# Regrouping key and query parts by transfers within SBUF, so that six of eight head pairs are stacked by one matmul

## Chip, cores and metric

The kernel runs on the 8 cores of one Trainium2 chip. All cores run the same program; two of them share one of four batch elements, each owning half of its 512 tokens. The metric is the device time of the slowest core, in microseconds, as the median of several runs.

## What is computed

The reference is a two-layer decoder on x (4 x 512 x 128). Each of six blocks is added to its input and normalised: a state-space block, a compressed memory, a quantised feed-forward, then in layer 1 causal self-attention, cross-attention to 32 context rows, and a mixture of eight experts. The change lies in the causal self-attention:

```python
def proj(W):
    return jnp.einsum('btc,oc->bto', x, W).reshape(b, t, h, hd).transpose(0, 2, 1, 3) * inv_sqrt_c
k = proj(W_key)
q = proj(W_query)
v = proj(W_value)
scores = jnp.einsum('bhqd,bhkd->bhqk', q, k) * hd ** (-0.5)
scores = jnp.where(causal, scores, -jnp.inf)
weight = jax.nn.softmax(scores, axis=-1)
out = jnp.einsum('bhqk,bhkd->bhqd', weight, v)
```

There are 16 heads of 8 channels, and the scores need nearly the accuracy of float32.

## The kernel before

The program is written by hand, engine by engine, with semaphores; each engine runs its list in order. SP issues the loads, PE the matmuls, ACT and DVE empty PSUM, POOL does small products. The order of PE's work around the change is written out (L1392 to L1454).

Keys (128 channels x 512 tokens) and queries (128 x 256 own tokens) are computed with channels on partitions. Each is split into three bf16 parts: ACT copies it to bf16 (`part[side][0]`, L580 and L582), DVE subtracts that from the product (L879, L882), ACT copies the rest to bf16 (`part[side][1]`, L585) and DVE forms the last part (L885). `side` is 0 for keys and 1 for queries. The semaphores are `part0` (two halves of the keys), `q_sb` (first count: part 0 of the queries), `part1[side]` and `part2[side]`.

A score in bf16 then needs six products of parts (`PRODUCTS`). A head has 8 channels, so the six are laid under one another as 48 rows, for two heads at partitions 0 to 47 and 64 to 111: a stack. There are eight pairs of heads, so eight key stacks and eight query stacks. PE makes a stack by three selection matmuls, one for each part, that add up in one bank (`stack_keys(p)`, L1287, and `stack_queries(g)`, L1296, with two pairs); ACT or DVE copies it to SBUF (`stack_k`, `stack_q`; ACT in order: L611 to L632).

The pairs are worked in four groups g of two pairs. For each group `scores(g, first, end)` (L1310) makes six score tiles in turn in three banks; DVE takes the row maxima of each (`row_maxima`, L890; L900 is the instruction) and splits them into three bf16 parts (L910 to L921). Tiles 0 and 1 need the group's first pair, 2 and 3 its second, 4 and 5 both (with 256 of the columns of each). PE's `maxima(g)` (L1331) transposes the parts, ACT copies them to `mT` (L600), and SP appends them to the query stacks by two transfers (L380), so that `turned_scores(n)` (L1347) gives scores less their maximum, with keys on partitions. ACT exponentiates these, POOL or DVE masks, and PE weighs the values (`weigh`, L1375). `turned_scores(0)` waits for the first two append transfers and for all eight key stacks.

`keep_warm(n, bank)` (L1047) issues n matmuls of ones whose result nobody reads, the fillers; their line is L1049. The constants of the selection (`sel_k`, `sel_q`) come with `pack_sel`, loaded at L370 behind `ya_ready`, well ahead of use. PE waits for that pack at L1392.

On SP the list is: loads, then `pack_att`, `pack_sel` and three loads of expert weights (L368 to L372), then the append transfers (L374 to L381), then the output.

The lines that name the order around the change are these:

```python
stack_keys(0)
pe.wait_ge(part2[1], 1)
stack_queries(0)
stack_keys(1)
scores(0, 0, 2)
stack_keys(2)
scores(0, 2, 4)
stack_queries(1)
scores(0, 4, 5)
stack_keys(3)
```

Of the kernel before, what the change touches and what calls it, by code (L numbers as in the profile page):

```python
# [6 lines left out]
ALU = mybir.AluOpType  # L7
# [3 lines left out]
BF16 = mybir.dt.bfloat16  # L11
I32 = mybir.dt.int32

B, T, D = 4, 512, 128
CORES = 8
SHARE = CORES // B
P = 128
NT = T // P
Q = T // SHARE
# [12 lines left out]
H, HD = 16, 8  # L32
NPAIR = H // 2
# [5 lines left out]
KEY_BANKS = (7, 4, 7, 4, 7, 4, 4, 7)  # L39
# [12 lines left out]
MAGIC = 1.5 * 2.0 ** 23  # L52
# [9 lines left out]
SMALL = 32  # L62
# [15 lines left out]
    "pack_lmask": ("lmask", "identb"),  # L78
    "pack_sel": ("tri_q", "live_k", "live_bits", "sel_k", "sel_q"),
}  # L80


def decoder(nc, a, shapes, out):
    with ExitStack() as ctx:
# [3 lines left out]
        def sem(name):  # L88
            return ctx.enter_context(nc.semaphore(name))
# [28 lines left out]
        views = {}  # L118
        for pack, members in PACKS.items():
            at = 0  # L120
            for n in members:
# [12 lines left out]
        w_k, w_q, w_v, w_p, k_bias = (views[n] for n in PACKS["pack_att"])  # L134
        c_q, c_bq, c_k, c_v, c_o, rows, hmask, vmask, wgate, before, ctx4 = (views[n] for n in PACKS["pack_cross"])
        lmask, identb = (views[n] for n in PACKS["pack_lmask"])
        tri_q, live_k, live_bits, sel_k, sel_q = (views[n] for n in PACKS["pack_sel"])
        xT = sb("xT", [P, T])
# [56 lines left out]
        part = [[token_mem(T + Q + i * T // 2, [T], BF16) for i in range(3)],  # L195
                [token_mem(T + Q + 3 * T // 2 + i * Q // 2, [Q], BF16) for i in range(3)]]
        stack_k = chan_mem(0, [NPAIR, T], BF16)
        stack_q = conv_mem(0, [NPAIR, Q], BF16)
# [37 lines left out]
        def tiles(t, n=P):  # L236
            return t.rearrange("p (a n) -> p a n", n=n)
# [57 lines left out]
        hq_magic = sem("hq_magic")  # L295
        hT_last = sem("hT_last")
        hT_ps = sem("hT_ps")
# [12 lines left out]
        mT_ps, mT_sb = sem("mT_ps"), sem("mT_sb")  # L310
        appended = sem("appended")
        st_ps, first_t0, exp_done = sem("st_ps"), sem("first_t0"), sem("exp_done")
# [46 lines left out]
        def _(sp):  # L359
# [11 lines left out]
            for e in range(0, SLICES, 3):  # L371
                sp.dma_start(experts[:, e:e + 3], a["w12"][:, e:e + 3]).then_inc(experts_loaded, 16)  # L372

            for g in range(QUADS):  # L374
# [319 lines left out]
        def _(dve):  # L694
# [169 lines left out]
            dve.wait_ge(hT_ps, NT)  # L864
            V.tensor_scalar(hqT[:, NT - 1], tiles(bank[7]), MAGIC, None, ALU.subtract).then_inc(hT_last, 1)
            for half in range(2):
# [175 lines left out]
        def _(pe):  # L1042
# [201 lines left out]
            for t in range(NT):  # L1244
                if t < NT - 1:
                    pe.wait_ge(hT_sb, t + 1)
                else:
                    pe.wait_ge(hT_last, 1)
                for c in range(FC):
                    last = mmul(bank[t // 2][:, t % 2 * P:(t % 2 + 1) * P], hqT[:, t, c], wdq[:, c], start=c == 0, stop=c == FC - 1)  # L1250
                last.then_inc(down_ps, 1)
# [35 lines left out]
            def stack_keys(p):  # L1287
                if KEY_BANKS[p] in KEY_BANKS[:p]:
                    pe.wait_ge(k_stacked, max(q for q in range(p) if KEY_BANKS[q] == KEY_BANKS[p]) + 1)
                for i in range(3):  # L1290
                    if p == 0:
                        pe.wait_ge((part0, part1[0], part2[0])[i], 2 if i == 0 else 1)
                    last = mmul(bank[KEY_BANKS[p]][:], sel_k[:, p, i], part[0][i][:], start=i == 0, stop=i == 2)  # L1293
                last.then_inc(k_ps, 1)

            def stack_queries(g):  # L1296

                if g >= 1:
                    pe.wait_ge(q_stacked, g)
                if g == 1:  # L1300
                    pe.wait_ge(q_sb, 2)
                for pr in range(2):
                    dst = bank[0][:, 0:Q] if (g, pr) == (0, 1) else bank[1][:, pr * Q:(pr + 1) * Q]
                    for i in range(3):
                        last = mmul(dst, sel_q[:, 2 * g + pr, i], part[1][i][:], start=i == 0, stop=i == 2)  # L1305
                    if (g, pr) == (0, 0):
                        last.then_inc(q_ps, 1)
                last.then_inc(q_ps, 1)
# [88 lines left out]
            stack_keys(1)  # L1397
            scores(0, 0, 2)
            stack_keys(2)
            scores(0, 2, 4)  # L1400
            stack_queries(1)
# [188 lines left out]
def shape_constants():  # L1590
# [21 lines left out]
    head = np.arange(P) // HD  # L1612
    sel = np.zeros((2, P, NPAIR, 3, P), f)
    for side in range(2):
        for p in range(NPAIR):
            for par in range(2):
                for g, product in enumerate(PRODUCTS):
                    for d in range(HD):
                        sel[side, (2 * p + par) * HD + d, p, product[side], 64 * par + g * HD + d] = 1.0
    k_bias = np.zeros((P, 1), f)  # L1620
    for par in range(2):
# [12 lines left out]
        "next8": (j == t - (P - COMP)).astype(f), "next32": (j == t - (P - CTX)).astype(f),  # L1634
        "sel_k": sel[0].astype(bf), "sel_q": sel[1].astype(bf), "k_bias": k_bias,
        "hmask": (head[:, None] == np.arange(H)[None, :]).astype(f),
        "vmask": (4 * np.arange(4)[None, :, None] + (np.arange(P) // CTX)[:, None, None] == head[None, None, :]).astype(f),
# [83 lines left out]
```

## Time and profile before

| What | Value |
|---|---|
| Median of 3 runs | 159.37 us (159.12 to 160.38) |
| The profiled execution: its time | 160.26 us |
| The profiled execution: span of its slowest core (core 2) | 158.4 us |
| Spans of the eight cores | 155.4 to 158.4 us |
| Busy share of the span: PE, DVE, ACT, POOL | 88%, 56%, 48%, 22% |
| Share of the chain that ended last: PE, DVE, DMA | 57%, 16%, 10% |

The span runs from the first to the last instruction of a core; what lies around it is 1.9 us here. PE, PEld, DVE, ACT, POOL and SP are the engines by the profile's names: TensorE's matmuls and its weight loads, VectorE, ScalarE, GpSimd and SyncE. Times inside are microseconds from the start of the span of core 2. In a timeline a row gives start, busy time, engine, line, operation, result and operands, count, and in brackets how long the engine was idle ahead of it and who ended that. Rows of like instructions that follow one another are merged.

### The profile page before, as it was taken

The numbers are of one execution on the slowest core, as the hardware profiler recorded it, in microseconds if no ns is written. First come the engines' busy times: TensorE is split into PE (matmuls) and PEld (weight loads), VectorE is DVE, ScalarE is ACT, GpSimd is POOL, SyncE is SP. The second block draws the span as 40 slices with busy tenths as digits, with TensorE's granted clock in tenths as the row PEclk, the third lists the DMA queues.
The fourth block names the chain that finished last, engine by engine and source line by source line (L and its number), as shares of the span: only waits on it lengthen the run. The fifth ranks groups of instructions, "written<-read, shape, count | busy, mean of one in ns | idle before, by whom it ended". The sixth has DMA issues, their size and how long they took to land.

```text
span 158.4 us, 3093 instructions; the slowest of 8 cores (155.4 to 158.4 us)
## 1 busy us (share of the span) xinstructions
PE 138.9 (88%) x1160; PEld 93.2 (59%) x1172; DVE 88.4 (56%) x305; ACT 75.9 (48%) x163; POOL 34.5 (22%) x53
## 2 busy tenths in 40 slices
PE   0399899999898899789999999998998999999970
PEld 0236446667573355464334355753566999999970
DVE  0055249965559997735997882535954652111251
ACT  3038875649601555365666588621372533333310
POOL 8100058015462000307402445002010000000011
PEclk9999999999999999999999999999999999999999
DMA  5299900029999900000000000000000000000000
GB/s 118 52 252 273 361 17 6 0 70 305 280 293 326 422 16 0 0 4 0 0 3 0 6 2 6 0 0 4 0 0 0 2 4 0 0 4 2 0 11 24
DMA packets 2873, 11.34 MB, mean 72 GB/s; under 512 B 473, under 2 KB 1321, under 8 KB 2346
## 3 DMA queue, kind: packets, MB, share of 16 engines
q1 hardware_dynamic: 2570, 10.88, 21.6%
q10 hardware_dynamic: 288, 0.26, 0.7%
q8 instruction: 9, 0.15, 0.4%
q14 instruction: 6, 0.05, 0.1%
HBM read 10.98 MB, written 0.13 MB: 70 GB/s over the span
## 4 chain that ended last, share of the span: by engine, by line
PE 57%; DVE 16%; DMA 10%; issue 6%; ACT 5%; POOL 2%; SPq 1%; POOLq 0%; DVEq 0%; ACTq 0%
PE bank L1545 10%; PE bank L1557 8%; DMA s_pack_ffn<-in_pack_ffn 6%; PE bank L1327 4%; DMA xT<-in_xT 3%; PE bank L1049 3%; PE bank L1293 3%; PE bank L1367 2%; PE bank L1388 2%; PE bank L1123 2%; PE bank L1305 2%; DVE hid_mem L853 2%; DVE x L716 2%; DVE stats L705 2%; PE bank L1125 2%
## 5 line engine op out<-in xcount | busy, mean ns | idle before, releaser
L405 POOL TENSOR_TENSOR rstd<-var,minus_half 128x2 f32<-128x2 f32 (+1 forms) x12 | 7.5, 624 | 73.4 <-DVE var L710 73.4
L457 ACT ACTIVATE level_mem<-bank 128x512 f32<-128x512 f32 (+2 forms) x30 | 12.7, 435 | 21.0 <-PE bank L1545 18.7
L1049 PE MATMUL bank<-warm 128*128 128x512 bf16 x77 | 20.3, 380 | 0.5 <-issue 0.3
L1545 PE MATMUL bank<-x5T,experts 128*128 128x128 f32 x144 | 19.1, 277 | 0.5 <-ACT x5T L457 0.5
L1557 PE MATMUL bank<-experts,level_mem 128*128 128x128 f32 x144 | 18.7, 275 | 0.0
L1545 PEld LDWEIGHTS bank<-x5T,experts 128*128 128x128 f32 x144 | 17.4, 192 | 0.6 <-issue 0.6
L900 DVE CUSTOM_DVE_ANT_0 level_mem<-bank,s_pack_sel 128x512 bf16<-128x512 f32 (+1 forms) x32 | 16.4, 553 | 2.4 <-PE bank L1327 2.3
L1557 PEld LDWEIGHTS bank<-experts,level_mem 128*128 128x128 f32 x144 | 17.4, 192 | 0.0
L1005 DVE SCALAR_TENSOR_TENSOR hq_mem<-bank,gates,hq_mem 128x128 f32<-128x128 f32 x16 | 5.6, 351 | 17.8 <-PE bank L1557 17.8
L1049 PEld LDWEIGHTS bank<-warm 128*128 128x128 bf16 x87 | 7.9, 98 | 8.2 <-issue 1.1
L1056 PE MATMUL bank<-xT,w_in 128*128 128x512 f32 x8 | 6.5, 989 | 6.5 <-DMA w_in<-in_w_in 6.5
L457 ACT ACTIVATE decay_mem<-bank 128x896 f32<-128x896 f32 (+1 forms) x12 | 9.7, 823 | 2.9 <-PE bank L1367 1.7
L733 DVE SCALAR_TENSOR_TENSOR conv_mem<-bank,s_pack_conv,conv_mem 128x511 f32<-128x511 f32 (+2 forms) x6 | 4.4, 747 | 9.6 <-ACT conv_mem L457 9.5
L412 POOL TENSOR_TENSOR decay_mem<-decay_mem,token_mem 128x512 f32<-128x512 f32 x4 | 5.6, 1415 | 18.0 <-ACT decay_mem L457 18.0
L1056 PEld LDWEIGHTS bank<-xT,w_in 128*128 128x128 f32 x8 | 2.5, 330 | 9.5 <-issue 9.5
L449 POOL TENSOR_TENSOR decay_mem<-decay_mem,s_pack_sel 128x384 int32<-128x384 int32 x5 | 5.0, 999 | 13.7 <-ACT decay_mem L457 13.7
L1327 PE MATMUL bank<-chan_mem,conv_mem 48*128 48x512 bf16 (+1 forms) x32 | 7.4, 329 | 0.6 <-issue 0.3
L705 DVE BATCH_NORM_STATS2 stats<-bank 128x6 f32<-128x128 f32 x12 | 3.2, 292 | 7.5 <-PE bank L1529 3.5
L457 ACT ACTIVATE chan_mem<-bank,s_pack_att 128x512 bf16<-128x512 f32 x8 | 5.5, 691 | 3.5 <-PE bank L1293 3.5
L1293 PE MATMUL bank<-token_mem,s_pack_sel 128*128 128x512 bf16 x22 | 6.1, 382 | 0.0
L1367 PE MATMUL bank<-conv_mem,chan_mem 51*128 51x64 bf16 (+3 forms) x64 | 5.8, 232 | 0.1
L716 DVE TENSOR_SCALAR x<-bank,mv,rstd 128x128 f32<-128x128 f32 x12 | 4.5, 405 | 1.3 <-POOL rstd L405 1.3
(249 smaller groups left out, 267.9 us busy)
## 6 DMA issues: line engine op xcount, KB each, us to landing
experts<-in_w SPq DMA_DIRECT2D x3, 1536.0 KB, 18.5
s_pack_sel<-in_pack_sel SPq DMA_DIRECT2D x1, 1712.0 KB, 10.6
s_pack_ffn<-in_pack_ffn SPq DMA_DIRECT2D x1, 768.0 KB, 9.3
s_pack_cross<-in_pack_cross SPq DMA_DIRECT2D x1, 748.0 KB, 11.2
s_pack_lev<-in_pack_lev SPq DMA_DIRECT2D x1, 576.0 KB, 5.6
s_pack_mem<-in_pack_mem SPq DMA_DIRECT2D x1, 576.0 KB, 12.0
s_pack_out<-in_pack_out SPq DMA_DIRECT2D x1, 384.0 KB, 9.8
s_pack_bc<-in_pack_bc SPq DMA_DIRECT2D x1, 320.0 KB, 4.4
```

The lines of the kernel that those rows point to most:

```text
L405: pool.tensor_tensor(rstd[:, k - 1, tt], var[:, k - 1, tt], minus_half[:, tt], ALU.pow).then_inc(rstd_ready[k - 1], 1)
L457: return nc.scalar.activation(out_, in_, func, **kw)
L705: last = V.bn_stats(stats[:, k - 1, t], source(t))
L716: V.tensor_scalar(dst[:, t], source(t), mv[:, k - 1, t, 0:1], rstd[:, k - 1, t:t + 1], ALU.subtract, ALU.mult).then_inc(x_ready[k - 1], 1)
L900: last = V.tensor_tensor_reduce(out=masked_scores[:, n % 4, lo:lo + keys], in0=dst[:, lo:lo + keys], in1=tri_q[:, T - keys:], scale=1.0, s ...
L1049: mmul(bank[free][:], warm[:, 0:P], warm[:], start=True, stop=True)
L1056: mmul(bank[c][:], w_in[:, c * P:(c + 1) * P], xT[:], start=True, stop=True).then_inc(xz_ready, 1)
L1293: last = mmul(bank[KEY_BANKS[p]][:], sel_k[:, p, i], part[0][i][:], start=i == 0, stop=i == 2)
L1327: last = mmul(dst[:, lo:lo + keys], stack_q[at(par), p, u * P:(u + 1) * P], stack_k[at(par), p, 0:keys], start=True, stop=True)
L1367: last = mmul(dst, stack_k[at(par, 3), n, t * P:(t + 1) * P], stack_q[at(par, 3), n, t * OWN:Q], start=True, stop=True)
L1545: last = mmul(dst[:, c * P:(c + 1) * P], experts[:, e, c * P:(c + 1) * P], x5T[:, u * P:(u + 1) * P], start=True, stop=True)
L1557: last = mmul(bank[DOWN_BANKS[u][e % 2]][:, 0:P], act_h[:, n % 4, c], experts[:, e, FF + c * P:FF + (c + 1) * P], start=c == 0, stop=c == ...
```

## The change

- The columns of the key and query weights are reordered on the host. The first 32 channels (pairs 0 and 1) stay. Of the other 96, position 32 + 3c + j gets channel 32 + 32j + c.
- SP gets six transfers within SBUF, behind the loads and ahead of the append transfers. Each takes rows 32 to 127 of one part (96 rows) and writes them as 32 rows of three column blocks: part i goes to rows 32i to 32i + 31. Afterwards block j holds, on 96 rows, all three parts of the 32 channels of pairs 2 + 2j and 3 + 2j. The targets lie in memory of `gact` (keys) and `x1` (queries). Each key transfer carries 96 KB, each query transfer 48 KB.
- Pairs 0 and 1 are stacked as before by three matmuls, which now take 32 rows. Pairs 2 to 7 are stacked by one matmul of 96 rows, for keys and for queries.
- Ahead of each of the six single key matmuls PE gets a filler into the bank that the matmul then writes, and a wait until all six transfers have landed (`regrouped`).
- The third score tile of group 0 moves ahead of `stack_keys(2)`.
- The selection constants shrink (two pairs in place of eight, and two small group matrices), and with them `pack_sel`.
- The semaphore `hT_last` goes; its signal and its wait use `hq_magic` with one count more.

```diff
+            for i in range(3):
+                for side, (ready, n) in enumerate((((part0, 2), (q_sb, 1)), ((part1[0], 1), (part1[1], 1)),
+                                                   ((part2[0], 1), (part2[1], 1)))[i]):
+                    sp.wait_ge(ready, n)
+                    sp.dma_start(grouped[side][SMALL * i:SMALL * (i + 1)], part[side][i][SMALL:]).then_inc(regrouped, 16)
...
+        grouped = [gact[:].rearrange("p u n -> p (u n)")[:, 0:3 * T // 2].bitcast(BF16).rearrange("p (g n) -> p g n", n=T),
+                   x1[:].rearrange("p t d -> p (t d)")[:, 0:3 * Q // 2].bitcast(BF16).rearrange("p (g n) -> p g n", n=Q)]
...
             def stack_keys(p):
                 if KEY_BANKS[p] in KEY_BANKS[:p]:
                     pe.wait_ge(k_stacked, max(q for q in range(p) if KEY_BANKS[q] == KEY_BANKS[p]) + 1)
-                for i in range(3):
+                for i in range(3 if p < 2 else 0):
                     if p == 0:
                         pe.wait_ge((part0, part1[0], part2[0])[i], 2 if i == 0 else 1)
-                    last = mmul(bank[KEY_BANKS[p]][:], sel_k[:, p, i], part[0][i][:], start=i == 0, stop=i == 2)
+                    last = mmul(bank[KEY_BANKS[p]][:], sel_k[0:SMALL, p, i], part[0][i][0:SMALL], start=i == 0, stop=i == 2)
+                if p >= 2:
+                    keep_warm(1, KEY_BANKS[p])
+                    pe.wait_ge(regrouped, 16 * 6)
+                    last = mmul(bank[KEY_BANKS[p]][:], group_k[0:3 * SMALL, p % 2], grouped[0][0:3 * SMALL, p // 2 - 1],
+                                start=True, stop=True)
                 last.then_inc(k_ps, 1)
...
                 for pr in range(2):
                     dst = bank[0][:, 0:Q] if (g, pr) == (0, 1) else bank[1][:, pr * Q:(pr + 1) * Q]
-                    for i in range(3):
-                        last = mmul(dst, sel_q[:, 2 * g + pr, i], part[1][i][:], start=i == 0, stop=i == 2)
+                    for i in range(0 if g else 3):
+                        last = mmul(dst, sel_q[0:SMALL, pr, i], part[1][i][0:SMALL], start=i == 0, stop=i == 2)
+                    if g:
+                        last = mmul(dst, group_q[0:3 * SMALL, pr], grouped[1][0:3 * SMALL, g - 1], start=True, stop=True)
...
-            scores(0, 0, 2)
+            scores(0, 0, 3)
             stack_keys(2)
-            scores(0, 2, 4)
+            scores(0, 3, 4)
...
-            V.tensor_scalar(hqT[:, NT - 1], tiles(bank[7]), MAGIC, None, ALU.subtract).then_inc(hT_last, 1)
+            V.tensor_scalar(hqT[:, NT - 1], tiles(bank[7]), MAGIC, None, ALU.subtract).then_inc(hq_magic, 1)
...
-                    pe.wait_ge(hT_last, 1)
+                    pe.wait_ge(hq_magic, NT + 1)
...
+    by_pairs = np.concatenate([np.arange(SMALL), SMALL + np.arange(3 * SMALL).reshape(3, SMALL).T.reshape(-1)])
...
-        "w_q": x["L1_attn_W_query"].T, "w_k": x["L1_attn_W_key"].T,
+        "w_q": x["L1_attn_W_query"].T[:, by_pairs], "w_k": x["L1_attn_W_key"].T[:, by_pairs],
```

## Rows read from the trace of the kernel before

**Rows 1.** Busy time of the engines in two stretches; last columns granted clock and DMA.

```profile
core 2: us, PE busy (x) PEld busy (x) DVE busy (x) ACT busy (x) POOL busy (x), PEclk, DMA share, GB/s
...
74.00:78.30 4.30, 4.30 (x23) 1.55 (x23) 4.05 (x17) 2.47 (x5) 3.17 (x3) 1.00 0.00 0
...
82.70:88.50 5.80, 5.60 (x41) 2.45 (x40) 4.48 (x20) 4.10 (x7) 1.42 (x2) 1.00 0.01 4
```

**Rows 2.** Timeline of DVE: the last parts and the row maxima.

```profile
70.96 1.03 DVE L885 TENSOR_TENSOR token_mem<-token_mem 128x512 bf16<-128x512 f32 x2
...
74.02 0.69 DVE L900 CUSTOM_DVE_ANT_0 level_mem<-bank,s_pack_sel 128x512 bf16<-128x512 f32 x1 [0.87 <-PE bank L1327]
...
75.86 0.69 DVE L900 CUSTOM_DVE_ANT_0 level_mem<-bank,s_pack_sel 128x512 bf16<-128x512 f32 x1
...
76.47 0.42 DVE L900 CUSTOM_DVE_ANT_0 level_mem<-bank,s_pack_sel 128x256 bf16<-128x256 f32 x1
...
76.81 0.42 DVE L900 CUSTOM_DVE_ANT_0 level_mem<-bank,s_pack_sel 128x256 bf16<-128x256 f32 x1
...
77.43 0.42 DVE L900 CUSTOM_DVE_ANT_0 level_mem<-bank,s_pack_sel 128x256 bf16<-128x256 f32 x1 [0.19 <-PE bank L1327]
...
85.94 0.69 DVE L900 CUSTOM_DVE_ANT_0 level_mem<-bank,s_pack_sel 128x512 bf16<-128x512 f32 x1 [0.84 <-PE bank L1327]
...
87.77 0.43 DVE L900 CUSTOM_DVE_ANT_0 level_mem<-bank,s_pack_sel 128x256 bf16<-128x256 f32 x1 [0.44 <-PE bank L1327]
...
90.50 0.15 DVE L921 TENSOR_TENSOR sparts<-srest,sparts 128x8 bf16<-128x8 f32 x1
```

**Rows 3.** The chain that ended last, in order of time: start, length, what.

```profile
90.80 0.27 PE bank L1342 x2
...
95.15 0.38 ACT mT L457
...
95.55 0.69 SPq L380
...
96.28 1.77 DMA conv_mem<-mT
...
98.10 0.71 PE bank L1367 x7
```

**Rows 4.** Timeline of PE: stacks (L1293, L1305), scores (L1327), turned scores (L1367).

```profile
71.55 0.81 PE L1293 MATMUL bank<-token_mem,s_pack_sel 128*128 128x512 bf16 x3
72.19 0.82 PE L1305 MATMUL bank<-token_mem,s_pack_sel 128*128 128x256 bf16 x6
...
75.17 0.83 PE L1305 MATMUL bank<-token_mem,s_pack_sel 128*128 128x256 bf16 x6
75.93 0.39 PE L1327 MATMUL bank<-chan_mem,conv_mem 48*128 48x256 bf16 x2
76.25 0.82 PE L1293 MATMUL bank<-token_mem,s_pack_sel 128*128 128x512 bf16 x3
77.01 0.39 PE L1327 MATMUL bank<-chan_mem,conv_mem 48*128 48x256 bf16 x2
...
84.55 0.71 PE L1367 MATMUL bank<-conv_mem,chan_mem 51*128 51x192 bf16 x8
```

**Rows 5.** Timeline of SP, whose rows are the issues of transfers.

```profile
32.61 0.43 SPq L370 DMA_DIRECT2D s_pack_sel<-in_pack_sel  x1
33.08 2.91 SPq L372 DMA_DIRECT2D experts<-in_w  x3
...
80.89 1.60 SPq L380 DMA_DIRECT2D conv_mem<-mT  x2
```

**Rows 6.** Timeline of ACT: part 0 of the keys, two key stacks, maxima.

```profile
69.10 0.66 ACT L457 ACTIVATE token_mem<-bank 128x256 bf16<-128x256 f32 x2
...
73.70 0.69 ACT L457 ACTIVATE chan_mem<-bank,s_pack_att 128x512 bf16<-128x512 f32 x1 [0.27 <-PE bank L1293]
...
83.72 0.69 ACT L457 ACTIVATE chan_mem<-bank,s_pack_att 128x512 bf16<-128x512 f32 x1 [0.39 <-PE bank L1293]
...
86.33 0.36 ACT L457 ACTIVATE mT<-bank 12x256 bf16<-12x256 bf16 x1
```

**Rows 7.** The page's issues of transfers: size of one, us from issue to landing.

```profile
s_pack_sel<-in_pack_sel SPq DMA_DIRECT2D x1, 1712.0 KB, 10.6
...
s_pack_att<-in_pack_att SPq DMA_DIRECT2D x1, 256.5 KB, 4.4
...
out<-x SPq DMA_DIRECT2D x2, 64.0 KB, 1.9
```

More of the change, by code:

```diff
@@ L78 @@
     "pack_lmask": ("lmask", "identb"),
-    "pack_sel": ("tri_q", "live_k", "live_bits", "sel_k", "sel_q"),
+    "pack_sel": ("tri_q", "live_k", "live_bits", "sel_k", "sel_q", "group_k", "group_q"),
 }
@@ L136, in decoder @@
         lmask, identb = (views[n] for n in PACKS["pack_lmask"])
-        tri_q, live_k, live_bits, sel_k, sel_q = (views[n] for n in PACKS["pack_sel"])
+        tri_q, live_k, live_bits, sel_k, sel_q, group_k, group_q = (views[n] for n in PACKS["pack_sel"])
         xT = sb("xT", [P, T])
@@ L295, in decoder @@
         hq_magic = sem("hq_magic")
-        hT_last = sem("hT_last")
         hT_ps = sem("hT_ps")
@@ L310, in decoder @@
         mT_ps, mT_sb = sem("mT_ps"), sem("mT_sb")
-        appended = sem("appended")
+        appended, regrouped = sem("appended"), sem("regrouped")
         st_ps, first_t0, exp_done = sem("st_ps"), sem("first_t0"), sem("exp_done")
@@ L1612, in shape_constants @@
     head = np.arange(P) // HD
-    sel = np.zeros((2, P, NPAIR, 3, P), f)
+    sel, group = np.zeros((2, P, 2, 3, P), f), np.zeros((2, P, 2, P), f)
     for side in range(2):
-        for p in range(NPAIR):
+        for p in range(2):
             for par in range(2):
@@ L1618, in shape_constants @@
                     for d in range(HD):
-                        sel[side, (2 * p + par) * HD + d, p, product[side], 64 * par + g * HD + d] = 1.0
+                        channel, row = (2 * p + par) * HD + d, 64 * par + g * HD + d
+                        sel[side, channel, p, product[side], row] = 1.0
+                        group[side, SMALL * product[side] + channel, p, row] = 1.0
     k_bias = np.zeros((P, 1), f)
@@ L1635, in shape_constants @@
         "sel_k": sel[0].astype(bf), "sel_q": sel[1].astype(bf), "k_bias": k_bias,
+        "group_k": group[0].astype(bf), "group_q": group[1].astype(bf),
         "hmask": (head[:, None] == np.arange(H)[None, :]).astype(f),
```

## The prediction

> **What bounds the kernel now.** I read the chain that ended last first, in order of time, then the busy time by stretches around the changed code, then the timelines of DVE, PE, ACT and SP there. All times are on the slowest core, from the start of its span.
>
> The changed code runs from 71.5 us to 86.9 us: PE stacks keys and queries and computes score tiles, and DVE takes the row maxima of each tile. Both are nearly full: in 74.00:78.30 PE is busy 4.30 of 4.30 us and DVE 4.05; in 82.70:88.50 PE 5.60 and DVE 4.48 of 5.80 [rows 1]. The clock is 1.00, the upper level (2.4 GHz), in both. A busy PE proves little, since it holds fillers and runs ahead where it can. What decides is which engine waits inside the loop. The DVE timeline shows it [rows 2]: its tiles follow one another without a pause (a 128x512 tile every 0.61 us, 75.86 to 76.47, a 128x256 half every 0.345, 76.47 to 76.81) except for three waits on a PE score tile, 0.19 us before 77.43, 0.84 before 85.94 and 0.44 before 87.77, together 1.47 us. The 0.87 us before 74.02 is the first tile of all, whose inputs the change leaves as they are.
>
> So PE holds DVE up in three places, and elsewhere DVE sets the pace. DVE's delay reaches the end. The parts of group 2's maxima leave DVE at 90.65 [rows 2], and the chain then runs through PE's transpose at 90.80, group 3's maximum copied by ACT, the two transfers that append it (0.69 us of issue, then 1.77 us to landing) and the turned scores that wait for them [rows 3]. Nothing after that starts by a clock of its own; PE is on most of the remaining chain. I therefore take a shift of DVE's tile at 87.77 as a shift of the end.
>
> **The unit prices.** Three 128x512 stacking matmuls take 0.64 us where another product follows at once (71.55 to 72.19), or 0.215 each; before a score tile they take 0.76 (76.25 to 77.01), so a change between full-height matmuls and 48-row ones adds about 0.11 [rows 4]. Six query matmuls take 0.76 with that change (75.17 to 75.93), so 0.109 each. Two concurrent 256-column score pairs plus the change take 0.32 (75.93 to 76.25). DVE starts on a tile 0.43 us after PE begins it (77.01 to 77.43 for the 256-column tiles).
>
> **What is removed and added on PE.** A stack of keys for pairs 2 to 7 goes from three matmuls to a filler and one: 0.76 to 0.54 us, six times, 1.3 us. Queries of groups 1 to 3 go from six matmuls to two: 0.76 to 0.33, three times, 1.3 us. Of these 2.6 us only what stands before a waiting DVE counts, at most the 1.47 us above. The filler is costed at the price of an ordinary 512-column matmul. Pairs 0 and 1 keep three matmuls, now of 32 rows; I price the change from the full-height fillers ahead of them like the change above, 0.1 us, and it falls before the first score tile (0 if there is none).
>
> **The new wait.** The six transfers sit on SP, in order: keys and queries of part 0, of part 1, of part 2. SP has nothing else to do there; behind them are the maxima transfers, first issued at 80.89 [rows 5], so SP must only be free by then. Keys of part 0 are complete when ACT ends at 69.76 [rows 6]; every later part is ready before SP comes to it (the last at 71.99, end of DVE's row at 70.96 [rows 2]).
>
> No row shows these transfers. By the nearest rows an issue lies between 0.43 us (a pack load) and 0.97 (mean of the three expert loads), with the maxima transfers, also SBUF to SBUF with unlike shapes on both sides, at 0.70: two take 1.60 us, the first 0.86 [rows 5]. I take 0.86 once, then 0.70, with 0.04 between: issues start at 69.79, 70.69, 71.43, 72.17, 72.91 and 73.65. From issue to landing the nearest rows are 1.77 us (maxima, 3 KB) [rows 3], 1.9 (the output, 64 KB) and 4.4 (pack_att, 256.5 KB from HBM) [rows 7]. The last transfer has 48 KB, so I take 1.9: landing at 75.55, PE going on at 75.6. No row excludes that it lands sooner than 1.77; then PE simply doesn't wait.
>
> The page DMA: Bandwidth & Descriptors of the Trainium skill (Anatomy of one DMA) gives about 2.0 us fixed plus bytes over 436 GB/s, fitted for transfers that GpSimd issues. The Trainium skill's page SBUF — State Buffer (Door 1: The DMA port swizzle) says that partitions 0 to 31 reach only 8 of the 16 ports, and a 32-partition band is what each of these transfers writes. An estimate from both pages is 2.2 us; by it the landing is 0.3 us later and the gain below 0.3 us smaller.
>
> PE comes to that wait early: the third score tile now stands ahead of it, which needs the second stack that ACT ends at 74.39 [rows 6]; tile at 74.43, filler at 74.75, wait at 74.97. While PE stands, everything behind waits: the fourth score tile, queries of group 1, and the tiles after.
>
> **The sum, along DVE.** The six tiles of a group are counted 0 to 5. Tile 3: PE 75.6 + 0.31 = 75.91, DVE 76.34 (before: 75.86). Then two query matmuls and a change (0.31 + 0.32): tile 4 at 76.54 on PE, DVE 76.97. Then 0.32, filler 0.22, stack 0.31: tile 5 at 77.39 on PE, DVE 77.82, against 77.43 before. The first group ends 0.39 us later, though its old wait of 0.19 is gone.
>
> In group 1 DVE sets the pace and PE has less to do, so the 0.39 stays as it is. It moves the maxima of group 0, and with them the transfers that append them: the second was issued 0.90 after 80.89 and landed 1.77 later, at 83.56; now 83.95. The turned scores wait for these and for the last key stack. Before, they began at 84.55 [rows 4], because ACT ended the last key stack only at 84.41 [rows 6]. Between group 0 and that stack PE has four key stacks and one query stack to make, 1.3 us less work (4 x 0.22 + 0.43), so now the landing decides: 84.0, or 0.55 us earlier. This gives back more than the wait took.
>
> The next score tile would be ready for DVE at 85.94 - 0.55 = 85.39; DVE, free at 85.10 before, is free at 85.49 and starts it then. The wait of 0.84 is gone. For the last tile of group 2 PE waits for ACT's copy of the maxima, which ended at 86.69 [rows 6] and now ends at 86.14; filler and change take 0.34, and DVE follows 0.43 after: 86.91. DVE itself is free at 86.79 (85.49 + 0.61 + 0.69). So the tile that began at 87.77 begins at 86.91: **0.86 us earlier**. What is late next is this handover (0.1 us), then DVE itself.
>
> **Costed at nothing.** The smaller constant load (1712 KB to 688 by its column count) had landed 10.6 us after its issue at 32.61 [rows 5, 7], some 28 us before PE needs it. The reordered weight columns have the same size. The last turned hidden tile now counts on hq_magic instead of a semaphore of its own: the same wait on the same instruction. The memory that the regrouped parts reuse had its last readers well before 60 us, so no wait arises. If that cover were gone, only the load could cost something, and it got shorter.
>
> The profiled execution took 160.26 us, 158.4 of it span; 0.86 less is 159.4. It stands 0.9 above the median of 159.37 that counts, so on the median's scale I forecast **158.5**.
>
> **Rivals.**
> 1. The transfers arrive in time. With issues of 0.43 us they land by 74.1, before PE comes to its wait at 75.07 (74.97 and the 0.1 at the start). Tile 5 of group 0 begins on DVE 2.22 us after that wait (75.6 to 77.82 in the sum), at 77.29; the appended maxima land at 83.42, the turned scores begin at 83.47 or 1.08 earlier, and the last tile of group 2 begins at 86.69 - 1.08 + 0.77 = 86.38: 1.39 us earlier, 158.0. For: simple loads issue in 0.43. Against: the only transfers of this kind take 0.70.
> 2. The wait eats the gain. With issues of 0.97 us the last starts at 74.84 and lands at 76.74. By the same steps tile 5 begins at 79.01, 1.58 us late, the turned scores at 85.19, and the last tile of group 2 at 88.10: 0.33 us later, 159.7. The gain is zero for a landing at about 76.4, 0.85 us after my figure. For: expert loads, the other three-dimensional pattern, average that. Against: the first of them is likely to carry most of it.
> 3. Slower: the last transfer takes as long as pack_att did, 4.4 us, from its issue at 73.65. PE stands until 78.1, tile 5 is 2.89 us late, the turned scores begin at 86.5, and the last tile of group 2 at 89.41: 1.64 us later, 161.0. It needs a landing after 78.0 to be slower by 1%. For: six transfers in flight at once on one queue, none so in this stretch before. Against: all six together are 432 KB, under a third of one expert load (1536 KB), on a queue that is idle otherwise.
> 4. The change doesn't do what it says: the shift of DVE doesn't reach the end, because the turned scores are held by something else than these two (ACT's exponentials, which run beside). Then the time stays at 159.4. Against: DVE and PE carry the chain there [rows 3], and ACT's row at 86.33 starts right behind its exponentials, which move with the turned scores.
>
> **How the numbers follow.** Forecast 0.45, rival 1 0.20, rival 2 0.18, rival 3 0.08, rival 4 0.09. Medians of three runs reached from 159.12 to 160.38, so each case spreads by some 0.4 us, and 1% (1.6 us) is about what a measurement here tells from no change. Rival 1 with that spread, and a forecast with all of DVE's 1.47 us gone, reach down to 157.4; rival 2 with its spread up to 160.3. Range 157.3 to 160.4. Faster by over 1% (below 157.8): half of rival 1's chance and a little of the forecast's, 0.17. Slower by over 1% (above 161.0): half of rival 3's and a bit of rival 2's spread, 0.08. Within: 0.75.
>
> **What would show it.** Right: DVE's waits of 0.84 and 0.44 us are gone or below 0.2; a PE wait on the regrouping of some 0.6 us before the third key stack, with DVE idle ahead of tiles 3 and 5; six SP issues of about 0.70 us from 69.8 on, the last landing near 75.5; turned scores some 0.5 us earlier relative to the first score tile. Wrong: a landing after 76.4, issues near 1 us, the first score tile moved by more than 0.1, or a stretch at the lower clock where PE stands.

## The result and the profile after

The changed kernel takes 170.42 us (168.59 to 171.40, four runs) where the kernel before takes 159.35: the ratio is 1.060, with an interval from 1.050 to 1.069. It is slower, by more than any rival had given. A ratio, here and below, is of executions in which neither die of the chip ran slower than the other, and stands where there were enough of them.

The page's rows of busy tenths in 40 slices of the span show at once where. They are those of the slowest core (core 7, span 166.8 us; the profiled execution took 168.59):

```profile
PE   0599999999997997888999999999988999999980
PEclk9999999999999999999555555699999999999997
```

The granted clock of TensorE is at its lower level, 1.2 GHz, for six slices in the middle and most of a seventh, and PE is busy there as elsewhere. All eight cores show such a stretch (spans and mean granted clocks of the shortest and the longest; the other six lie between 164 and 166 us, at 0.905 to 0.913):

```profile
core 1: 162.8 us, clock 0.930
...
core 7: 166.8 us, clock 0.913
```

Busy time by stretches of core 7 (length; then for PE, PEld, DVE, ACT and POOL the busy time and the count; granted clock, DMA share, GB/s), as [rows 1] for before:

```profile
70.79:74.31 3.52, 2.97 (x18) 1.41 (x17) 1.81 (x6) 1.72 (x3) 3.02 (x3) 1.00 0.35 98
74.31:79.70 5.39, 4.70 (x23) 1.27 (x21) 5.26 (x25) 3.95 (x10) 1.99 (x2) 1.00 0.00 0
79.70:106.99 27.29, 27.28 (x168) 10.14 (x166) 12.95 (x58) 12.29 (x20) 7.06 (x10) 0.50 0.01 2
```

Until 79.70 the clock is 1.00 and DVE is busy 5.26 of 5.39 us: the row maxima follow one another almost without a pause. Then the clock is 0.50 for 27.29 us, PE is busy throughout, and DVE falls to 12.95. The timeline of DVE, as [rows 2], shows the same turn:

```profile
73.27 0.69 DVE L907 CUSTOM_DVE_ANT_0 level_mem<-bank,s_pack_sel 128x512 bf16<-128x512 f32 x1 [0.87 <-PE bank L1341]
...
75.10 0.68 DVE L907 CUSTOM_DVE_ANT_0 level_mem<-bank,s_pack_sel 128x512 bf16<-128x512 f32 x1
75.72 0.42 DVE L907 CUSTOM_DVE_ANT_0 level_mem<-bank,s_pack_sel 128x256 bf16<-128x256 f32 x1
...
76.55 0.42 DVE L907 CUSTOM_DVE_ANT_0 level_mem<-bank,s_pack_sel 128x256 bf16<-128x256 f32 x1
...
87.06 0.69 DVE L907 CUSTOM_DVE_ANT_0 level_mem<-bank,s_pack_sel 128x512 bf16<-128x512 f32 x1 [2.28 <-PE bank L1341]
...
89.42 0.42 DVE L907 CUSTOM_DVE_ANT_0 level_mem<-bank,s_pack_sel 128x256 bf16<-128x256 f32 x1 [0.73 <-PE bank L1341]
...
95.20 0.42 DVE L907 CUSTOM_DVE_ANT_0 level_mem<-bank,s_pack_sel 128x256 bf16<-128x256 f32 x1 [1.11 <-PE bank L1341]
...
97.10 0.42 DVE L907 CUSTOM_DVE_ANT_0 level_mem<-bank,s_pack_sel 128x256 bf16<-128x256 f32 x1 [1.12 <-PE bank L1341]
```

In group 0 the wait of 0.19 us of [rows 2] is gone (76.55 carries no bracket). In group 2, after the fall, the wait of 0.84 is 2.28, that of 0.44 is 0.73, and group 3 has new ones of 1.11 and 1.12. From there to the end of the low stretch the chain that ended last (start, length, what) is PE alone. It holds the same 32 matmuls of weighing at the lower level and, behind it, at the upper:

```profile
98.96 2.29 PE bank L1402 x32
...
108.23 1.22 PE bank L1402 x32
```

The transfers, which the prediction had put at the centre, are quick. Timeline of SP:

```profile
68.93 0.71 SPq L379 DMA_DIRECT2D gact<-token_mem  x1
69.69 0.59 SPq L379 DMA_DIRECT2D x<-token_mem  x1
...
72.21 0.58 SPq L379 DMA_DIRECT2D x<-token_mem  x1
```

The issues of transfers between 68 and 76 us (KB each, us from issue to landing), as [rows 7]:

```profile
gact<-token_mem SPq DMA_DIRECT2D x3, 96.0 KB, 2.2
x<-token_mem SPq DMA_DIRECT2D x3, 48.0 KB, 2.0
```

The timeline of PE on core 7, as [rows 4], shows that nothing waits for them there:

```profile
69.83 1.03 PE L1056 MATMUL bank<-warm 128*128 128x512 bf16 x4
70.79 0.82 PE L1300 MATMUL bank<-token_mem,s_pack_sel 32*128 32x512 bf16 x3
71.45 0.81 PE L1317 MATMUL bank<-token_mem,s_pack_sel 32*128 32x256 bf16 x6
72.10 0.81 PE L1300 MATMUL bank<-token_mem,s_pack_sel 32*128 32x512 bf16 x3
...
73.78 0.37 PE L1341 MATMUL bank<-chan_mem,conv_mem 48*128 48x512 bf16 x1 [0.55 <-ACT chan_mem L464]
74.08 0.39 PE L1056 MATMUL bank<-warm 128*128 128x512 bf16 x1
74.31 0.38 PE L1304 MATMUL bank<-gact,s_pack_sel 96*128 96x512 bf16 x1
...
79.30 0.27 PE L1356 MATMUL bank<-s_pack_lmask,sparts 128*12 128x128 bf16 x2 [0.39 <-DVE sparts L928]
...
116.44 0.33 PE L1512 MATMUL bank<-s_pack_bc,x 128*128 128x128 f32 x1 [0.24 <-DVE x L723]
```

The last transfer lands at 72.21 + 2.0 = 74.2, and the first single matmul follows its filler 0.23 us later, at 74.31, with no bracket. Two other cores, 0 and 6, wait 0.16 us for them. From 69 us to the fall, PE's longest pause on core 7 is 0.55 us, for ACT's copy of the second stack. The kernel before has no such pause: there the third key stack stood ahead of the third score tile, which the change moved.

I call the time from the first score tile on DVE to the turn of x4 on PE, the first matmul behind the attention, the stretch. Its last row for the kernel before is

```profile
108.02 0.33 PE L1498 MATMUL bank<-s_pack_bc,x 128*128 128x128 f32 x1 [0.23 <-DVE x L716]
```

so it took 108.02 - 74.02 = 34.00 us on core 2, and 116.44 - 73.27 = 43.17 on core 7 after: 9.17 more. Core 7 begins it 0.75 earlier, and what follows it takes 50.36 against 50.38. 9.17 - 0.75 - 0.02 is the whole difference of the spans, 8.4 us.

Core 7 shows only one of two places where the clock fell. Counted from a core's first score tile on DVE, it fell 6.5 and 6.4 us behind it on cores 1 and 7, the late place, but 1.0 to 2.4 us behind it on the six others, the early place. One of those is core 3, whose first score tile starts at 71.20 (columns as above):

```profile
core 3: us, PE busy (x) PEld busy (x) DVE busy (x) ACT busy (x) POOL busy (x), PEclk, DMA share, GB/s
68.72:71.20 2.48, 2.45 (x15) 1.13 (x14) 0.78 (x3) 1.35 (x3) 1.97 (x2) 1.00 0.42 119
71.20:72.70 1.50, 0.98 (x4) 0.38 (x4) 1.50 (x5) 0.41 (x2) 1.50 (x2) 1.00 0.13 34
72.70:100.00 27.30, 27.15 (x111) 7.47 (x114) 17.48 (x76) 13.29 (x24) 6.32 (x9) 0.50 0.01 2
```

The first row holds the twelve 32-row matmuls, the second the pause of 0.55 us.

### The profile page after: what moved, and what is told of

The parts are those of the page before. It is cut to its first block, busy times and chain, and to the rows that moved or that the text cites. A ratio compares the mean times of both kernels' runs of the same rounds, so it can differ in the third digit from the quotient of the medians.

```text
span 166.8 us, 3075 instructions; the slowest of 8 cores (162.8 to 166.8 us)
## 1 busy us (share of the span) xinstructions
PE 149.2 (89%) x1154; PEld 93.8 (56%) x1154; DVE 88.5 (53%) x305; ACT 75.8 (45%) x163; POOL 34.4 (21%) x53
## 4 chain that ended last, share of the span: by engine, by line
PE 65%; DVE 17%; issue 5%; ACT 5%; DMA 3%; POOL 2%; POOLq 0%; DVEq 0%; ACTq 0%
PE bank L1559 9%; PE bank L1571 8%; PE bank L1056 7%; PE bank L1341 4%; PE bank L1402 4%; PE bank L1381 4%; DMA w_in<-in_w_in 3%; DVE conv_mem L740 3%; PE bank L1088 2%; PE bank L1130 2%; DVE hid_mem L860 2%; DVE x L723 2%; DVE stats L712 2%; PE bank L1132 2%; POOL rstd L412 1%
## 5 line engine op out<-in xcount | busy, mean ns | idle before, releaser
L1056 PE MATMUL bank<-warm 128*128 128x512 bf16 x93 | 29.0, 421 | 0.0
L1056 PEld LDWEIGHTS bank<-warm 128*128 128x128 bf16 x93 | 8.7, 101 | 11.4 <-issue 4.6
L1341 PE MATMUL bank<-chan_mem,conv_mem 48*128 48x512 bf16 (+1 forms) x32 | 10.2, 427 | 0.8 <-ACT chan_mem L464 0.5
L1381 PE MATMUL bank<-conv_mem,chan_mem 51*128 51x64 bf16 (+3 forms) x64 | 8.1, 316 | 0.0
L1341 PEld LDWEIGHTS bank<-chan_mem,conv_mem 48*128 48x128 bf16 x32 | 2.1, 99 | 9.0 <-issue 7.2
L1381 PEld LDWEIGHTS bank<-conv_mem,chan_mem 51*128 51x128 bf16 x64 | 4.7, 120 | 3.8 <-issue 1.4
```

What stands on the lines that cost most here:

```text
L1056: mmul(bank[free][:], warm[:, 0:P], warm[:], start=True, stop=True)
L1341: last = mmul(dst[:, lo:lo + keys], stack_q[at(par), p, u * P:(u + 1) * P], stack_k[at(par), p, 0:keys], start=True, stop=True)
L1381: last = mmul(dst, stack_k[at(par, 3), n, t * P:(t + 1) * P], stack_q[at(par, 3), n, t * OWN:Q], start=True, stop=True)
```

## The experiments

Why did the clock fall? Four theories: **A**, the stacks of pairs 0 and 1 have 32 rows in place of 128; **B**, there are fewer matmul columns (12 x 512 net of the fillers, the 2.6 us of the prediction); **C**, it is PE's matrix work, columns times rows, and the change cut both; **D**, the transfers disturb. The stretch, and which cores held, are of the profiled execution. e1 to e4 ran on one chip, e5 to e8 on a second, e9 to e11 on a third and e12 on a fourth, each with the kernel before beside it. On the second chip none of these executions lost the clock in the stretch, so a comparison of e5 to e8 with e1 to e4 changes the chip too.

| Run | Cores that held 1.00 | Stretch where held, us | Time, us (before there) | Ratio, interval |
|---|---|---|---|---|
| e1 | 1 | 32.90 | 168.54 (160.07) | 1.043, 1.031 to 1.054 |
| e2 | 8 | 33.97 to 34.01 | 159.49 (160.07) | 0.999, 0.995 to 1.003 |
| e3 | 1 | 34.72 | 173.60 (160.07) | none |
| e4 | 6 | 32.89 to 32.92 | 166.39 (160.07) | 1.030, 1.018 to 1.043 |
| e5 | 8 | 33.68 to 33.80 | 161.33 (160.87) | none |
| e6 | 8 | 34.71 to 34.74 | 162.76 (160.87) | none |
| e7 | 8 | 33.98 to 34.00 | 161.32 (160.87) | none |
| e8 | 8 | 33.67 to 33.77 | 160.48 (160.87) | none |
| e9 | 8 | 32.90 to 33.00 | 160.52 (161.37) | 0.995, 0.991 to 0.998 |
| e10 | 8 | 32.90 to 33.01 | 160.56 (161.37) | 0.996, 0.993 to 0.999 |
| e11 | 4 | 32.90 to 33.00 | 167.30 (161.37) | none |
| e12 | 7 | 32.89 to 32.91 | 169.77 (160.19) | 1.065, 1.057 to 1.072 |

"Held" is of the stretch alone; ahead of it single cores of several runs, e2 and e7 among them, show 0.50 from about 65 us for 6.8 us. On the chips of e5 to e11 some dies show a granted clock of 0.81 outside the stretch, most of it in the expert stage, whatever the kernel; so the stretch, and medians from one chip, are compared.

**e1: the change with full-height stacks for pairs 0 and 1.**

```diff
-  mmul(..., sel_k[0:SMALL, p, i], part[0][i][0:SMALL], ...)
+  mmul(..., sel_k[:, p, i], part[0][i][:], ...)
-  mmul(dst, sel_q[0:SMALL, pr, i], part[1][i][0:SMALL], ...)
+  mmul(dst, sel_q[:, pr, i], part[1][i][:], ...)
```

> The changed kernel, with the stacks of pairs 0 and 1 (six key matmuls of 512 columns, six query matmuls of 256) on all 128 rows again, as before the change; all else is as in the change. Theory A (low rows): the granted clock fell because these matmuls occupy 32 rows; with all rows it stays at 1.00 through the score stage, and the time is that of the transfers in time, about 158.0 us (157.5 to 159). Theory B (fewer columns): the clock fell because six key stacks and three query stacks lost two thirds of their matmuls; it falls here too, near 80 us, and the time is 168 to 171 us. If both are needed, the low clock comes in fewer cores or for a shorter stretch, 160 to 168 us.

Seven cores still fell (at 78 to 83 us), so A alone doesn't explain it. All seven fell in the late place, 6.7 to 8.6 us behind the first score tile, none in the early one. Core 1 held, and shows what the change is worth without the fall. Busy time in 66 to 106 us of that core and of one that fell (columns as above):

```profile
core 1: us, PE busy (x) PEld busy (x) DVE busy (x) ACT busy (x) POOL busy (x), PEclk, DMA share, GB/s
66.00:106.00 40.00, 37.49 (x332) 18.57 (x333) 27.20 (x108) 24.66 (x49) 13.21 (x16) 1.00 0.05 13
...
core 7: us, PE busy (x) PEld busy (x) DVE busy (x) ACT busy (x) POOL busy (x), PEclk, DMA share, GB/s
66.00:106.00 40.00, 38.23 (x244) 16.17 (x247) 23.12 (x94) 22.08 (x43) 12.09 (x14) 0.74 0.04 12
```

Same program, nearly the same busy time of PE, and 88 matmuls fewer done at 0.74. Core 1's stretch is 32.90 us, 1.10 less than before; the others took 40.6 to 42.1.

**e2: the kernel before with 32-row stacks for pairs 0 and 1.**

```diff
-  mmul(..., sel_k[:, p, i], part[0][i][:], ...)
+  tall = slice(0, SMALL if p < 2 else P)
+  mmul(..., sel_k[tall, p, i], part[0][i][tall], ...)
```

> The kernel before, with nothing changed but that the matmuls that stack pairs 0 and 1 take 32 rows in place of 128 (the rows left out hold zeros in the selection). Theory A (low rows): the granted clock falls in the score stage by this alone, and the time rises by some 5 to 11 us. Theory B (fewer columns): the clock stays at 1.00; the time is that of before, 159.4 us, or 0.1 us more for one change of the array's shape.

(The queries alike.) The clock held in the stretch and the time is that of before: A alone does nothing.

**e3: the change with its columns given back by fillers.**

```diff
-                    keep_warm(1, KEY_BANKS[p])
+                    keep_warm(2, KEY_BANKS[p])
...
+                if g:
+                    keep_warm(2, 1)
```

> The changed kernel, with one filler more ahead of each of the six single key matmuls and two ahead of each of the three short query stacks, so that PE streams as many columns there as before the change; pairs 0 and 1 stay on 32 rows. Theory B (fewer columns): the clock stays at 1.00 and the time is near that of before, 159 to 160 us, since the PE time saved is spent again. Theory A (low rows): the clock still falls in most cores, and the time stays at 166 us or more.

Columns as before, yet seven cores fell, for 6.8 to 34.1 us (by the spans two to five in each of the five other executions): B alone is out too. All seven fell in the early place, 0.3 to 2.0 us behind the first score tile. Columns and the 32 rows are those of e2 on the same chip, which held: what e3 has besides are fillers in place of stacking matmuls, the single ones of 96 rows, the transfers, and the moved score tile with its pause.

**e4: the kernel before with as many matmuls as the change, all on 128 rows, without transfers.** It leaves parts 1 and 2 of pairs 2 to 7 out of the stacks.

```diff
-                for i in range(3):
+                if p >= 2:
+                    keep_warm(1, KEY_BANKS[p])
+                for i in range(3 if p < 2 else 1):
...
-                    for i in range(3):
+                    for i in range(1 if g else 3):
```

> The kernel before without the transfers, all stacks on 128 rows, with the matmuls of the change in number: pairs 2 to 7 are stacked from part 0 alone by one matmul (a filler ahead of the key one), and the third score tile stands ahead of the third key stack. It leaves out parts 1 and 2 of the keys and queries of pairs 2 to 7. Theory A (low rows): the clock stays at 1.00 and the time is about 158.0 us. Theory B (fewer columns): the clock falls in the score stage, and the time is 166 to 171 us.

Six cores held with 32.9 us and two fell (from about 80 us, for 20.5): fewer columns, with no transfer at all, can cost the clock, again in the late place. The moved score tile with its pause is in this run too. Over four executions of eight cores each, 12 of the 32 spans here are those of a core that fell, and 24 of 32 in e1 on the same chip, whose single matmuls have 96 rows and which has the transfers.

**e5: e1 and ten fillers more; e6: e1 with the fillers of e3; e7: the kernel before with the six transfers, which nothing reads; e8: e5 with single matmuls of 128 rows.**

```diff
 e5, against e1
-                    keep_warm(1, KEY_BANKS[p])
+                    keep_warm(2 if p >= 5 else 1, KEY_BANKS[p])
+                if g >= 2:
+                    keep_warm(1, 1)
-            scores(0, 0, 3)
+            scores(0, 0, 2)
+            keep_warm(2, 5)
+            scores(0, 2, 3)
-            scores(1, 2, 4)
+            scores(1, 2, 3)
+            keep_warm(1, 5)
+            scores(1, 3, 4)
+            keep_warm(2, 5)
 e7, against the kernel before
+                    sp.dma_start(grouped[side][SMALL * i:SMALL * (i + 1)], part[side][i][SMALL:]).then_inc(regrouped, 16)
...
+            sp.wait_ge(regrouped, 16 * 6)
 e8, against e5
+                V.memset(grouped[side][3 * SMALL:], 0.0).then_inc(regrouped, 8)
-                    ... group_k[0:3 * SMALL, p % 2], grouped[0][0:3 * SMALL, p // 2 - 1] ...
+                    ... group_k[:, p % 2], grouped[0][:, p // 2 - 1] ...
```

> The changed kernel with all 128 rows in the stacks of pairs 0 and 1, and with eight fillers more, put where PE waited for ACT or DVE: two ahead of the third score tile, three in group 1 ahead of its fourth tile and its maxima, one in each of the key stacks of pairs 5, 6 and 7 and of the query stacks of groups 2 and 3 (ten in all). Theory A (32-row matmuls alone) and theory B (fewer columns alone) have both failed as the whole cause: 32 rows alone left the clock at 1.00, and fewer columns alone lost it in two cores of eight. Theory C: what counts is PE's work as a whole, rows times columns, in the stretch from the first stack to about 83 us, and the change cut both. By C the clock holds in more cores than in the run with all rows (one of eight), and where it holds in all, the time is that of the transfers in time, about 158.0 us; with some cores lost 163 to 168. Theory D (the wait for the transfers or the 96-row matmuls cost the clock, whatever else PE does): the clock falls in most cores and the time stays at 166 or more.

> The changed kernel with all 128 rows in the stacks of pairs 0 and 1 and with the fillers of the earlier run (two ahead of each single key matmul, two ahead of each short query stack). Columns are those of before, rows nearly so (96 in place of 128 in nine stacks); the transfers and the order of the change stay. Theory C: the clock holds in all or nearly all cores; the time is 158.5 to 160. Theory D: it falls in most cores, 166 us or more.

> The kernel before with the six transfers added on SP and nobody who reads what they write (and the one semaphore less); the stacks are those of before. Theories A, B and C: the clock stays at 1.00 and the time is that of before, within 0.5 us, as the transfers land off the path. Theory D in the form that the transfers themselves disturb PE or the clock: slower by 2 us or more.

> The run with the fillers in PE's waits, and also the single matmuls of pairs 2 to 7 on all 128 rows; DVE clears the 32 rows that the transfers leave, in its idle time ahead of the parts (about 1 us of work in a wait of 2.7 us). Theory C: more rows, so the clock holds in at least as many cores as in that run; with all of them held, about 158.0 us. Theory D: the clock falls in most cores, 166 us or more.

All four held in all cores. In e7 33.98 to 34.00 us is the stretch of before: the transfers alone do nothing, and as e4 fell without them, D is out as the whole cause. e3 and e6 differ in the rows of pairs 0 and 1, and one core held in e3, eight in e6; e1 and e5 differ in fillers, and one held in e1, eight in e5. These two pairs differ in the chip too. But where the cores fell says the same for e1 and e3, which ran on one chip: with 32 rows and the columns given back (e3) they fell only in the early place, with full rows and fewer columns (e1) only in the late one, and with both cuts (the change) in both. So rows and columns both count. That it is their product that counts, C, is not shown. The ten fillers of e5 and e8 cost 0.8 of the 1.1 us, and e6's cost more than all of it.

**e9: e8 with only the five fillers in PE's pauses; e10: the same with 96 rows; e11: e9 without the five; e12: the change and the five, pairs 0 and 1 on 32 rows.** The five are the lines `keep_warm(2, 5)`, `keep_warm(1, 5)` and `keep_warm(2, 5)` between score tiles in the diff of e5.

```diff
 e9, against e8
-                    keep_warm(2 if p >= 5 else 1, KEY_BANKS[p])
+                    keep_warm(1, KEY_BANKS[p])
-                if g >= 2:
-                    keep_warm(1, 1)
 e11, against e9
-            keep_warm(2, 5)
-            keep_warm(1, 5)
-            keep_warm(2, 5)
 e12, against e10
-  mmul(..., sel_k[:, p, i], part[0][i][:], ...)
+  mmul(..., sel_k[0:SMALL, p, i], part[0][i][0:SMALL], ...)
```

> The full-height version with ten more fillers (e8), less the five fillers that stand ahead of the key stacks of pairs 5 to 7 and the query stacks of groups 2 and 3; the five in the pauses of TensorE stay (two ahead of the third score tile of group 0, one and two around the fourth of group 1). From the first score tile to the turn of x4 the kernel before takes 34.00 us, e8 took 33.7; of e8's five other fillers three (0.65 us) lie ahead of the turned scores, where VectorE's wait on a score tile is 0.84 us with them and 0.19 us in the run with fewer columns. Theory C (the granted clock goes by the matrix work, columns times rows, that TensorE does; five fillers in the thin stretch are enough): granted clock 1.00 from 66 to 106 us in all eight cores, that stretch 32.9 to 33.1 us, span 1.0 us under that of the kernel before on the same die, time 158.8 to 159.6 where that of before is 159.4 to 160.1. Rival (the ten fillers were all needed): the clock falls to half in some cores, as in the run with fewer columns, time 162 to 169.

> As e9, but the single matmuls read 96 rows as in the change, not 128. Theory C, if the missing quarter of the rows of these ten matmuls is small beside the five fillers: clock 1.00 in all cores, the stretch from the first score tile to the turn of x4 32.9 to 33.1 us, time that of e9 within 0.5 us. If that quarter decides: the clock falls to half in one or more cores, their stretch is 40 us or more, and the time 162 to 169.

> As e9, but without the five fillers: all stacks on 128 rows, the number of matmuls that of the change. Theory C: as the run with fewer columns, which had the same rows and columns in the stretch (clock held in six of eight cores): some cores hold with a stretch of 32.9 us, one to four fall to half with 40 us or more, time 163 to 168. Rival (full rows in every stack are enough): the clock holds in all eight cores, time 158.5 to 159.5.

> The change plus only the five fillers in TensorE's pauses: as e10, but the stacks of pairs 0 and 1 read 32 rows, as in the change, in place of 128; the matmuls and their columns are those of e10. Theory C (rows times columns): these stacks are 12 matmuls in a row with a quarter of the rows each, so the stretch from 70 to 74 us is thin again, and the clock falls to half in most cores, their stretch from the first score tile to the turn of x4 is 38 us or more, time 163 to 172. Rival (columns alone count, rows do not): clock 1.00 in all cores, stretch 33.0 to 33.1 us, time within 0.5 us of that of e10.

e9 and e10 held in all cores and are faster than before by half a per cent, 0.85 and 0.81 us in the medians; the intervals exclude 1. The height of the single matmuls, 96 or 128 rows, makes no difference there. Without the five fillers (e11, on the same chip) four cores fell, all in the late place, one of them for 3.4 us only: this is the clearest test, as nothing but the five fillers differs. Over four executions, 9 of 32 spans in e11 are those of a core that fell for long, against 24 of 32 in e1, which has 96 rows in place of 128 in the single matmuls: without the fillers the height seems to count there too, though the chips differ. With them, but with 32 rows in pairs 0 and 1 (e12), one core fell in the profiled execution, and by the spans one or two of eight in each of the three others, another one each time. The expectation had "most cores", so the lower rows weigh less than I had thought once the pauses are filled; yet one core is enough, and the time is 169.77. That e10 held and e12 didn't is again a comparison of two chips. Two cores of that execution, in the same stretches of the program (columns as above):

```profile
core 1: us, PE busy (x) PEld busy (x) DVE busy (x) ACT busy (x) POOL busy (x), PEclk, DMA share, GB/s
...
68.90:72.20 3.30, 3.29 (x19) 1.35 (x18) 1.60 (x5) 1.73 (x3) 2.83 (x3) 1.00 0.37 104
72.20:102.90 30.70, 30.69 (x125) 8.30 (x128) 18.33 (x78) 13.33 (x24) 7.36 (x9) 0.50 0.01 1
...
core 2: us, PE busy (x) PEld busy (x) DVE busy (x) ACT busy (x) POOL busy (x), PEclk, DMA share, GB/s
...
69.60:72.90 3.30, 3.13 (x18) 1.35 (x18) 1.59 (x5) 1.72 (x3) 2.84 (x3) 1.00 0.37 105
72.90:103.00 30.10, 29.29 (x292) 14.21 (x295) 21.63 (x91) 20.15 (x38) 9.25 (x12) 1.00 0.01 2
```

Core 1 fell at 72.2, in the early place, having been busy 3.29 of 3.30 us. The twelve 32-row matmuls lie in these 3.30 us; three score tiles and two of the fillers follow them, with no pause. Core 2 did the same, was busy 3.13, and held.

In e9 what is left of DVE's waits on score tiles after the first is two short ones. Timelines of DVE and PE on core 5:

```profile
72.59 0.69 DVE L909 CUSTOM_DVE_ANT_0 level_mem<-bank,s_pack_sel 128x512 bf16<-128x512 f32 x1 [0.87 <-PE bank L1343]
...
83.69 0.69 DVE L909 CUSTOM_DVE_ANT_0 level_mem<-bank,s_pack_sel 128x512 bf16<-128x512 f32 x1 [0.19 <-PE bank L1343]
...
85.25 0.42 DVE L909 CUSTOM_DVE_ANT_0 level_mem<-bank,s_pack_sel 128x256 bf16<-128x256 f32 x1 [0.17 <-PE bank L1343]
```

```profile
69.25 1.03 PE L1058 MATMUL bank<-warm 128*128 128x512 bf16 x4
70.12 0.81 PE L1302 MATMUL bank<-token_mem,s_pack_sel 128*128 128x512 bf16 x3
...
105.49 0.33 PE L1519 MATMUL bank<-s_pack_bc,x 128*128 128x128 f32 x1 [0.23 <-DVE x L723]
```

Of 1.47 us [rows 2] 0.36 remain, so 1.11 are gone, and the stretch is 105.49 - 72.59 = 32.90: 1.10 shorter.

## Why the prediction was wrong

The step that failed is the one that priced PE's removed work: "Of these 2.6 us only what stands before a waiting DVE counts". It took every duration from rows at the upper level [rows 1] and let the work taken from PE be time and nothing else. That work also kept the clock up: five fillers in its place held it in all eight cores (e9), and without them four lost it (e11). The change takes away 2.6 us of columns, cuts twelve matmuls to 32 rows and the twelve single ones to 96, and the six fillers that it brings don't make up for it; the clock fell in all eight cores, and the stretch that should have become 0.86 us shorter became 9.17 longer on the slowest core. A lower clock stood among the signs of being wrong, "where PE stands", but no rival had it as a mechanism, and PE hardly stands before the fall. The kernel before itself spoke for it: 88% of PE's span is work, and 20.3 us of it are fillers whose results nobody reads.

The Trainium skill, page TensorE: Matmul & The Clock Gate (Why this matters for your kernels), says to keep long idle gaps out from between bursts of matmuls, since such a gap drops the clock. By that rule this kernel would have held it; the trace doesn't agree: PE's longest pause from 69 us to the fall on core 7 was 0.55 us, and e12's core 1 fell out of a stretch that was busy 3.29 of 3.30 us. How tall the matmuls are counts as well, by the places of the falls in e1 and e3.

The other steps, seen where the clock held:

- **What bounds the kernel**: right. DVE's waits were what could be won, and their shift reaches the end of the attention in full (1.11 gone, stretch 1.10 shorter); rival 4 is out.
- **The unit prices at the upper level**: right. Three 32-row matmuls take 0.66 us (70.79 to 71.45) where three tall ones took 0.64 [rows 4]. The tenth for the change from tall fillers to 32 rows is there: from the first of the four fillers to the first stack 0.96 (69.83 to 70.79), with tall stacks in e9 0.87 (69.25 to 70.12).
- **The transfers**: mis-sized. Issues take 0.71 and then about 0.58, not 0.86 and 0.70, and from the first issue to the last landing it is 5.3 us (68.93 to 74.2), not 5.76. With that PE doesn't wait on core 7, and at most 0.16 us elsewhere, where 0.6 was predicted: rival 1's course. From issue to landing the trace has 2.0 and 2.2 us where I took 1.9. The Trainium skill, DMA: Bandwidth & Descriptors (Anatomy of one DMA), fits transfers that GpSimd issues by a fixed 2.0 us plus bytes over 436 GB/s, which would give an estimate of 2.1 and 2.2 here; the trace agrees within 0.1 us. The 2.2 us that the prediction estimated for the last transfer, of 48 KB, was 0.2 too long.
- **The sum**: the gain where the clock holds is 1.10 us, between the forecast's 0.86 and rival 1's 1.39, since two waits of 0.19 and 0.17 us remain in group 2. In the time of all eight cores e9 gives 0.85.

What stays open: why, of cores that run the same program, one falls and the next holds, by how much each row of a matmul counts, and how much of the fall is due to the pauses. The moved score tile makes a pause of 0.55 us, and the removed work leaves one of 0.30, for DVE (e1, e4 and e11 have both); the five fillers fill them and add work at once, and no run moves the tile alone. The pauses are not the whole cause: e12's core 1 fell without one, and e6 held in all cores with the pause of 0.55. The runs show that it differs between executions, and the direction: with full rows in pairs 0 and 1 and the pauses filled, all cores held.

## What to carry to other kernels

Before taking matmuls away from a busy TensorE, ask whether they, or the fillers among them, hold its clock; the profile's granted clock of every core is the first thing to look at after such a change, and where each core's clock fell tells causes apart. Make up for what is removed with full-height matmuls in pauses of TensorE that another engine causes: five of them there kept a gain of 1.1 us whole (e9), where five others, some of them on the path, cost 0.8 of it (e8). One core at the lower clock decides the time of all eight.

## What was not expected of the hardware

- The granted clock fell while PE was nearly always busy, and then stayed at the lower level for 27.3 us on core 7 although PE was busy 27.28 of 27.29 us; in e3 for up to 34.1 us.
- The height of a matmul, which changes nothing in its duration (0.66 against 0.64 us for three), went with where the clock fell: 1.0 to 2.4 us behind the first score tile in six cores of the change, whose twelve matmuls have 32 rows, and never before 6.7 us with 128 rows (e1). In the kernel before, the same 32 rows do nothing (e2).
- A transfer within SBUF of 96 KB is issued in 0.58 us (0.71 for the first) and lands in 2.2, six of them with no effect on the stretch of the kernel before (e7).
